# Expert matmuls beside the attention in 64-row halves, two tiles at a time, and six of sixteen expert passes placed behind it

**Profile.** The page is one execution under the profiler, slowest core; times in us unless marked ns, Lnnn a source line. Parts: engine busy times, 40 slices in busy tenths (PEclk is TensorE's granted clock), DMA queues, the critical chain, the costliest instruction groups (busy, mean ns, idle before and its releaser), DMA issues.

```text
span 1838.4 us, 34464 instructions; the slowest of 8 cores (1829.3 to 1838.4 us)
## 1 busy us (share of the span) xinstructions
PE 1787.3 (97%) x12018; PEld 738.0 (40%) x12018; DVE 835.3 (45%) x1490; ACT 903.2 (49%) x1568; POOL 189.8 (10%) x186
## 2 busy tenths in 40 slices
PE   4999999999999999997999999999999999999999
PEld 3444433333333333333444444333433333333344
DVE  6678334344443444447415883343443434334343
ACT  6232465556555555565221324555566555565500
POOL 0366100000000000000003670000000000000000
PEclk9999999999999999999999999999999999999999
DMA  9554511121264222226463544111112642121263
GB/s 266 89 111 97 149 25 36 36 48 36 45 181 88 36 47 36 36 36 147 129 201 112 115 95 132 24 25 36 36 27 48 158 93 36 24 36 25 46 186 136
DMA packets 104995, 150.11 MB, mean 82 GB/s; under 512 B 58880, under 2 KB 59136, under 8 KB 98176
## 3 DMA queue, kind: packets, MB, share of 16 engines
q1 hardware_dynamic: 97056, 97.18, 18.6%
q0 software_dynamic: 7776, 50.74, 16.8%
HBM read 156.07 MB, written 25.30 MB: 99 GB/s over the span
## 4 chain that ended last, share of the span: by engine, by line
PE 93%; DMA 5%; SPq 1%; DVE 1%; issue 0%; ACT 0%; DVEq 0%; ACTq 0%
PE P L361 53%; PE P L448 12%; PE P L384 8%; PE P L404 7%; PE P L313 6%; PE P L412 3%; DMA s_kT<-x 2%; PE P L336 1%; PE P L356 1%; DMA rec<-s_RR 1%; DMA s_XS<-rec 1%; DMA part<-s_R 1%; PE P L298 0%; DMA s_RS<-s_Z 0%; PE P L323 0%
## 5 line engine op out<-in xcount | busy, mean ns | idle before, releaser
L361 PE MATMUL P<-s_w,s_xnT 128*128 128x512 bf16 x4096 | 945.5, 381 | 12.3 <-DVE s_R L581 12.3
L862 ACT ACTIVATE s_Z<-P,s_negm 128x512 bf16<-128x512 f32 (+3 forms) x1280 | 692.4, 624 | 495.5 <-PE P L384 495.5
L581 DVE SCALAR_TENSOR_TENSOR s_R<-P,s_wcol,s_R 128x512 f32<-128x512 f32 x512 | 384.1, 751 | 601.3 <-PE P L361 601.2
L361 PEld LDWEIGHTS P<-s_w,s_xnT 128*128 128x128 bf16 x4096 | 374.5, 98 | 524.2 <-issue 120.4
L448 PE MATMUL P<-s_xnT,s_w 128*128 128x512 bf16 x1024 | 226.2, 379 | 0.9 <-DVE s_kT L584 0.9
L404 PE MATMUL P<-s_Z,s_vh 128*32 128x512 bf16 (+3 forms) x2560 | 179.0, 350 | 0.0
L384 PE MATMUL P<-s_qo,s_kT 64*128 64x512 bf16 (+3 forms) x1280 | 173.2, 349 | 2.0 <-DVE s_aug L735 2.0
L884 POOL DMA_DIRECT2D s_w<-wex x36 | 19.2, 533 | 1325.9 <-PE P L361 1325.9
L448 PEld LDWEIGHTS P<-s_xnT,s_w 128*128 128x128 bf16 x1024 | 97.7, 98 | 127.1 <-issue 13.5
L818 ACT ACTIVATE s_XS<-s_R 128x1024 bf16<-128x1024 bf16 x32 | 33.8, 1056 | 212.0 <-POOL s_R L918 212.0
L361 PE MATMUL P<-s_w,s_qo 128*128 128x512 bf16 x512 | 122.4, 382 | 0.0
(11 more groups left out here) (83 smaller groups left out, 758.1 us busy)
## 6 DMA issues: line engine op xcount, KB each, us to landing
s_w<-wex POOLq DMA_DIRECT2D x36, 1024.0 KB, 8.9
s_R<-x SPq DMA_DIRECT2D x64, 256.0 KB, 5.5
s_kT<-x SPq DMA_DIRECT2D x22, 512.0 KB, 7.8
s_w<-wqk POOLq DMA_DIRECT2D x8, 1024.0 KB, 9.7
s_kT<-s_R SPq DMA_DIRECT2D x128, 64.0 KB, 2.0
s_qo<-s_R SPq DMA_DIRECT2D x128, 64.0 KB, 2.0
s_XS<-rec SPq DMA_DIRECT2D x32, 256.0 KB, 4.7
part<-s_R SPq DMA_DIRECT2D x32, 256.0 KB, 5.1
```

Of the source, the lines that this page charges most:

```text
L361: mm = t.matmul(bank[:, 0:512], src[:, fc * L + tt * 128: fc * L + (tt + 1) * 128], wsl[:, fc * 512:(fc + 1) * 512], start=(fc == 0 and e ...
L581: v.scalar_tensor_tensor(a, bank[:, 0:512], wcol[:, tt * 8 + e: tt * 8 + e + 1], a, op0=ALU.mult, op1=ALU.add).then_inc(s_ac, 1)
L862: a = sc.activation(pt(m, kp, h)[:, off:512], P[2 + kp * 2 + h][:, off:512], AF.Exp, bias=negm[:, c:c + 1])
```

**Timings so far.**

- time, median of 3 (lowest to highest): 1835.96 us (1834.55 to 2109.77)
- the profiled execution: its time / span of the slowest core: 1839.92 us / 1838.4 us
- busy: TensorE / ScalarE / VectorE: 1787.3 (97%) / 903.2 (49%) / 835.3 us (45%)
- expert and output groups, line 361, with the bf16 weights from `xnT`: 4096 matmuls, 945.5 us busy
- chain that ended last, by engine: PE 93%, DMA 5%
- spans of the eight cores: 1829.3 to 1838.4 us
- granted TensorE clock, by core: 0.997 to 1.000

**Reference program.**

```python
xn = layernorm(x)                                     # x: (16, 2048, 1024), f32
q, k, v = xn @ Wq.T + bq, xn @ Wk.T + bk, xn @ Wv.T + bv   # 16 heads of 64
q, k = apply_rope(q) * scale, apply_rope(k)
dots = where(i < j, -1e5, einsum('bnih,bnjh->bnij', q, k))  # causal
attn = softmax(dots) @ v;  attn = attn @ Wo.T + bo
w = softmax(xn @ gate_w + gate_b);  w = where(w >= 0.1, w, 0);  w = w / sum(w)
ffn = sum(w[:, e:e+1] * (xn @ expert_w[e] + expert_b[e]) for e in range(8))
return x + attn + ffn                                 # dense: every expert on every token
```

**Modification.** Each step of the loop now takes two slots and one pair of expert groups, 16 pairs of 64-row matmuls: in the first eight, tile `ta` uses rows 0 to 63 and tile `ta + 1` rows 64 to 127 of each 128-row block of the contraction; in the last eight the halves are swapped, and the two banks receive the rest of their sums. A new semaphore, `hf`, holds the second eight until the first are done. The pair waits for both banks to be empty, and VectorE empties both one after the other. Scores are issued one key block at a time, with the values of the pair before between two of them. Ten passes are left between the slots and six go to the tail, five of them ahead of the old tail and as 128-row groups. The last reciprocal and scaling of a sequence move into the first of these passes, the other scalings from slot 12 to slot 18 of a head pair. The expert weights and v weights are loaded in the new order.

```diff
-FILL = (10, 14)
+NBETWEEN = 10
...
-    out = []
+    out = [("moe", p // 8, p % 8, tt) for p in range(NBETWEEN, 15) for tt in range(NT)]
...
-        first = sum(FILL) * (m // 2) + (FILL[0] if m % 2 else 0)
-        return range(first // 8, (first + FILL[m % 2]) // 8)
+        return range(m - 1, m + 1) if m % 2 else range(0)
...
+        def two_groups(s, j):
+            p, ta = 2 * j // NT, 2 * j % NT
+            icol, e = p // 8, p % 8
+            ld = load_no(s, "ex", icol, e)
+            g = GN[(s, icol, e, ta)]
+            if ta == 0:
+                wait_weights(ld)
+            if g >= 2:
+                t.wait_ge(s_ac, g)
+            def part(tt, fc, lo, start):
+                return t.matmul(P[tt % 2][:, 0:512],
+                                xnT[lo:lo + 64, fc * L + tt * 128: fc * L + (tt + 1) * 128],
+                                W[ld % 2][lo:lo + 64, fc * 512:(fc + 1) * 512],
+                                start=start and fc == 0, stop=not start and fc == NFC - 1)
+            for fc in range(NFC):
+                part(ta, fc, 0, True)
+                mb = part(ta + 1, fc, 64, True)
+                if fc == NFC - 1:
+                    mb.then_inc(s_hf, 1)
+                yield
+            t.wait_ge(s_hf, s * NSLOT // 2 + j + 1)
+            for fc in range(NFC):
+                ma = part(ta, fc, 64, False)
+                mb = part(ta + 1, fc, 0, False)
+                if fc == NFC - 1:
+                    ma.then_inc(s_mo, 1)
+                    mb.then_inc(s_mo, 1)
+                yield
...
-        def scores(s, m):
+        def scores(s, m, kp):
...
-            fill = experts(s)
-            for m in range(NSLOT):
-                scores(s, m)
-                if m % 2 == 0 and m > 0:
+            scores(s, 0, 0)
+            for j in range(NSLOT // 2):
+                m = 2 * j
+                fill = two_groups(s, j)
+                if m > 0:
                     values(s, m - 2)
                     values(s, m - 1)
-                for _ in range(FILL[m % 2]):
+                scores(s, m, 1)
+                for _ in range(8):
                     next(fill)
+                scores(s, m + 1, 0)
+                scores(s, m + 1, 1)
+                for _ in range(8):
+                    next(fill)
+                if m + 2 < NSLOT:
+                    scores(s, m + 2, 0)
...
             for m in range(NSLOT):
                 dc, win, ds = SLOTS[m]
+                if m > 0:
+                    for g in done_in(m - 1):
+                        evict(s, *order[g])
                 if ds == 0 and m > 0:
                     pd, pw, _ = SLOTS[m - 1]
                     sums(s, pd, pw)
                 mask(s, m, 0)
-                ready = [order[g] for g in done_in(m)]
-                evict(s, *ready[0])
                 mask(s, m, 1)
-                for g in ready[1:]:
-                    evict(s, *g)
...
-                    if WIN0[win] + ds == 12:
+                    if WIN0[win] + ds == 18:
                         scale_out(s, dc - 1)
...
-                    if tt == (2 if s == 0 else 5):
+                    if (icol, e, tt) == (NBETWEEN // 8, NBETWEEN % 8, 5):
                         recip(s, NP - 1)
-                    if tt == (7 if s == 0 else 11):
+                    if (icol, e, tt) == (NBETWEEN // 8, NBETWEEN % 8, 11):
                         scale_out(s, NP - 1)
```

More of the change, by code:

```diff
@@ L67, in group_numbers @@
     for s in range(BC):
[L68 to L72, removed]
+        for p in range(NBETWEEN):
+            for tt in range(NT):
+                num[(s, p // 8, p % 8, tt)] = len(num)
         for kind, icol, e, tt in tail_steps(s):
@@ L257, in build_program @@
     s_mo = sem("mo")
+    s_hf = sem("hf")
     s_ac = sem("ac")
@@ L376, in scores @@
+        def scores(s, m, kp):
             dc, win, ds = SLOTS[m]
             mg = s * NSLOT + m
[L378 to L388, removed]
+            kc = ds * 2 + kp
+            off = max(0, (kc - 4 * win) * 128)
+            if mg > 0:
+                t.wait_ge(s_ex, 2 * (mg - 1) + kp + 1)
+            for h in range(2):
+                mm = t.matmul(P[2 + kp * 2 + h][:, off:512],
+                              kT[h * 64:h * 64 + 64, dc * L + kc * 128: dc * L + (kc + 1) * 128],
+                              qo[h * 64:h * 64 + 64, dc * L + win * 512 + off: dc * L + (win + 1) * 512],
+                              start=True, stop=True)
+            mm.then_inc(s_sc, 1)
@@ L756, in vector_program @@
                     moments(1, moment_slot(m))
+            for g in done_in(NSLOT - 1):
+                evict(s, *order[g])
             sums(s, NP - 1, NWIN - 1)
@@ L760, in vector_program @@
                     evict(s, icol, e, tt)
-                    if tt == (2 if s == 0 else 5):
+                    if (icol, e, tt) == (NBETWEEN // 8, NBETWEEN % 8, 5):
                         recip(s, NP - 1)
-                    if tt == (7 if s == 0 else 11):
+                    if (icol, e, tt) == (NBETWEEN // 8, NBETWEEN % 8, 11):
                         scale_out(s, NP - 1)
+                if kind == "moe" and (icol, e) == (1, 7):
                     if s == 0:
@@ L931, in pool_program @@
                         g.wait_ge(s_mo, GN[(s, p // 8, p % 8, NT - 1)] + 1)
[L932 to L942, removed]
+                        load_expert(s, (p + 2) // 8, (p + 2) % 8)
+            for p in range(NBETWEEN, 16):
+                if p == 13 and s == 0:
+                    g.wait_ge(s_av, win_no(s, NP - 1, NWIN - 1) + 1)
+                    load_v(0)
+                    g.wait_ge(s_on, NP)
+                    load_v(1)
+                g.wait_ge(s_mo, GN[(s, p // 8, p % 8, NT - 1)] + 1)
+                if p + 2 < 16:
+                    load_expert(s, (p + 2) // 8, (p + 2) % 8)
+                else:
+                    load_expert(s, 15 - p, 8)
             if s == 0:
```

**Effect.** The edit saved 1.1% of the run time.

The changed kernel takes 0.9893 of the time before, 95% interval 0.986 to 0.9925: about 20 us of 1836, to some 1816 us. (Of its five executions, 1815.19 to 2020.78 us, three ran slower, at a lower granted clock on one half of the chip; the ratios here leave such executions out, so the median of the five, 1959.94 us, is not used.) The spans of the eight cores are 1803.7 to 1813.6 us at a granted clock of 0.998 to 1.000.

The account below looks back on a forecast made before the run. TensorE never rests in attention, so its own steps were taken to bound the kernel. The terms summed as 1836 - 60 + 26 + 10 - 5 = 1807 us, range 1772 to 1850.

Parts of the forecast that it names:

- Three changes of shape fewer, about 60 us: TensorE in attention: 64-row experts share the scores' shape, saving about 0.37 us in each of 160 pairs of slots.
- The move of eight matmuls per pair to the tail by itself brings nothing: Expert matmuls moved from attention to the tail: they keep their price there, so no gain.
- Both banks fill at once, 26 us: Attention: TensorE waits some 0.4 us for VectorE to empty banks behind short diagonal values, 64 pairs, 26 us lost.
- Small waits elsewhere, 10 us: Other small waits of the changed kernel, the semaphore `hf` among them, were put at 10 us lost.
- Reciprocal and scaling early, 5 us: Early reciprocal and scaling: should save some 5 us of waits like the 3.28 us one.
- The rival: Expert halves in attention: 0.245 us a pair sustained, about 77 us more, near 1915 us; slower by over 2% given 0.11.

**Why the prediction was right, and where it was off.**

The prediction was 1807 us, faster by less than 2%; measured were 0.9893 of the time before, about 1816 us, inside its range.

**The main cause.** The kernel is faster because TensorE changes the shape of its matmuls less often. The excess, the time of a pair of slots beyond 0.2133 us per 512 columns, tells it: with experts and scores both in 64-row halves, a pair of slots without masks loses 0.29 us, where it lost 0.62 before and loses 0.71 with whole expert matmuls in the same new order. 0.33 us in 160 pairs are 53 us. With only the form of the experts undone the kernel took 1.0042 of the time before, against 0.9893 with it. The trace agrees with what the Trainium skill says under TensorEngine Tiling (Array Packing), Key Properties, that changing the tiling mode drains TensorE: the excess was 0.10 to 0.14 us at each change, and 0.00 to 0.02 us where experts and scores follow each other in one shape and nothing is waited for.

**"Three changes of shape fewer, about 60 us."** Right in kind, 53 in size. Of their excess of 0.27 us the two blocks of experts gave up 0.23, and the scores 0.10 of 0.22. The price was taken a little high: three times the 0.11 us that the runs of 14 and 10 matmuls give are 0.33 us, but the prediction took 0.37, as if the whole excess of 0.62 were five changes; some 0.05 of it is the step of 24 matmuls, 0.2155 us each and not 0.2133.

**"The move of eight matmuls per pair to the tail by itself brings nothing."** Not tried alone. Placement and order together, with whole matmuls that each wait for their own bank, took 1.0071 of the time before, 13 us more: the new order splits the scores around the values and has six blocks in a pair of slots where the old one had five, and each block keeps its price. In halves the split adds no change of shape, so the form is worth 0.42 us a pair, 67 us, against whole matmuls in the new order.

**"Both banks fill at once, 26 us."** Right, 22 in size: with VectorE emptying half of each bank, which leaves half of those sums out, the kernel took 22 us less, and the steps of the scores behind the short values of a masked pair fell from 0.59 to 0.17 us. The forecast that VectorE is done 1.75 us after the group and TensorE back 0.15 us later was 1.74 and 0.15 in the place that was read. Pairs behind full values did not wait, as forecast. The waits were not equal: of the excess of the scores 0.42 us behind the last pair of slots of a pair of heads, about 0.37 in later windows and 0.16 in the second pair of slots, whose values are 0.22 us longer than others of their width in both kernels. Why these differ was not tried.

**"Small waits elsewhere, 10 us."** Nearly all of it is the semaphore `hf`, which holds the second eight pairs of matmuls until the first eight are done: 0.165 us in the 64 masked pairs, 10.5 us. With nothing between the halves the kernel took some 49 us more. The Trainium skill has under TensorEngine Tiling (Array Packing), Gotcha 1: PSUM Pressure, that different row tiles cannot use one PSUM bank at the same time and that the program must see to it, and `hf` is there for that; no run here leaves it out.

**"Reciprocal and scaling early, 5 us."** The first tail took 132.3 us more for 640 matmuls that step at about 0.2155 us (137.9 us), so some 6 us of waits went; the last one took 137.6 more, so none did. TensorE's longest wait for VectorE there was 1.5 to 3.9 us before, by core, and 0.8 to 2.8 us in the changed kernel, so waits like the 3.28 us one became shorter and did not vanish. That this came by the move of the reciprocal and the scaling, and not by that of the passes, was not tried. Net of the 3 us by which the moved matmuls step above 0.2133 us, the tails gave 3.

**The step that was off.** 53 for 60 is the largest miss. By the terms as measured, -53 + 22 + 10.5 - 3 is about -23 us, where the stages give -23.3 and the ratio -20, so the terms account for the time. The two largest misses, 7 us of saving and 4 us of waits too many, partly cancel in the sum, but each is small beside its term, so it was more than luck.

**The rival.** That a pair of 64-row matmuls goes at 0.245 us for good, for a time near 1915 us (its terms add to 1924), fell: sixteen in a row stepped in 1.73 us, 0.216 a pair. It rested on a row of four score matmuls that took 0.49 us; the row names 512 columns, the width of the first, but by the trace two of the four have 384. That is 0.37 us of columns and 0.11 of the change of shape.

**What to carry to other kernels.**

Where matmuls of several shapes take turns, count the blocks of one shape in a period and price each change from the steps between runs of two lengths (here 14 and 10 matmuls gave 0.215 us a matmul and 0.11 us a change). A full-size matmul split into two row halves of two different tiles cost no more here (0.216 us a pair, bf16, 512 columns), and it can remove the change. Such a split ties two accumulators together: both finish at once and are wanted back at once, and the halves must be kept apart. So put enough other work between pairs for the emptying of both banks (here 1.9 us from the end of the group to TensorE's return) and at least a third of a microsecond between the halves. Here those two waits, 22 and 10 us, are what the split still costs.

**What was not expected of the hardware.**

Only the time from a row half's last matmul to the next one that waits for its completion: about 0.33 us for 64x512 bf16, counted from where the next matmul could have started, covered by 0.43 us of other matmuls and only half covered by 0.16. And when an increment is taken from the matmul before the last, in the kernel with whole expert matmuls in the new order, VectorE began 0.03 us after the group instead of 0.33: 0.2155 us of it is that matmul, the rest the later start of what follows. With the longer scores this was enough to hide a wait of 0.42 us.
